# Two layers in flight in every stretch: two arenas in place of a loop with single ends

### What is the reference?

```python
def _L0_cond_ref(x, c, ...):                      # B, L, D = 4, 512, 256
    cc = silu(c)
    params = ...                                  # five quantised linears on cc, wa0 to wa4
    s_msa, sc_msa, g_msa, s_mlp, sc_mlp, g_mlp = jnp.split(params, 6, axis=1)
    mx = layernorm(x) * (1 + sc_msa[:, None, :]) + s_msa[:, None, :]
    i = bitlinear(mx, wi, ni)                     # rmsnorm, 8-bit rounding per token, ternary weight
    f = sigmoid(bitlinear(mx, wf, nf))
    i = silu(i) * (1 - f)
    o = hgrn_scan(i, f)                           # h[t] = f[t] * h[t-1] + i[t]
    g = bitlinear(mx, wg, ng)
    o = rmsnorm(o, gn, 1e-05) * silu(g)
    x = x + g_msa[:, None, :] * bitlinear(o, wo, no_)
    mlp_in = layernorm(x) * (1 + sc_mlp[:, None, :]) + s_mlp[:, None, :]
    return x + g_mlp[:, None, :] * hgrn_mlp(mlp_in, wm1, nm1, wm2, nm2)   # hidden 1024, gate and value

def _L1_cond_ref(x, c, ...):
    c6 = silu(c) @ Wc + bc
    sh_msa, sc_msa, g_msa, sh_mlp, sc_mlp, g_mlp = jnp.split(c6, 6, axis=-1)
    xm = modulate(ln(x), sh_msa, sc_msa)
    q, k, v = xm @ Wq + bq, xm @ Wk + bk, xm @ Wv + bv      # 16 heads of 16
    w = softmax(einsum('bqhc,bkhc->bhqk', q / 16, k))
    x = x + g_msa[:, None, :] * (einsum('bhqk,bkhc->bqhc', w, v) @ Wo + bo)
    xm2 = modulate(ln(x), sh_mlp, sc_mlp)
    return x + g_mlp[:, None, :] * (gelu(xm2 @ W1 + b1) @ W2 + b2)

x = _L0_cond_ref(x, cond_1024, ...)
x = _L1_cond_ref(x, cond_1024, ...)
```

### What was edited?

The loop is gone. Four stretches follow each other, each with two layers in flight: L0(0) with L0(1), L0(2) with L1(0), L0(3) with L1(1), L1(2) with L1(3). SBUF is laid out as two arenas. `a_arena` holds the ternary weights and the tiles of one L0 instance, and in the last stretch an L1 instance. `b_arena` holds the second L0 instance in the first stretch, and from then on an L1 instance. In the last stretch the L1 instance in `a_arena` has one pair of PSUM banks for its scores and one bank for values; the one in `b_arena` has two pairs and one bank. L1's weights lie where the raw ternary weights lay, and are loaded once those are signed. Each engine has its own order string in each stretch, and the generators yield at more places. `x2`, `gate1` and `c6col` are doubled.

```diff
-            with pe.Fori(0, B - 1) as b:
-                in_turn(layer0_tensor(pe, b + 1), layer1_tensor(pe, b), order=BOTH)
-            in_turn(layer1_tensor(pe, B - 1))
+            in_turn(a0["tensor"](pe, 0), a1["tensor"](pe, 0), vectors_tensor(pe), order=FIRST["tensor"])
             pe.wait_ge(consts_in, N_CONSTS)
+            pe.wait_ge(pool_consts, POOL_CONSTS)
+            in_turn(a0["tensor"](pe, 1), b0["tensor"](pe, 0), order=SECOND["tensor"])
+            in_turn(a0["tensor"](pe, 2), b0["tensor"](pe, 1), order=THIRD["tensor"])
+            in_turn(b0["tensor"](pe, 2), b1_["tensor"](pe, 0), order=LAST["tensor"])
...
+        a0 = first_layer("a", a_tiles(a_arena, A_AT), *a_in[0], 5)
+        a1 = first_layer("b", a_tiles(b_arena, C_WORDS), *a_in[1], 2)
+        b0 = second_layer("c", b_tiles(b_arena), 0, 2)
+        b1_ = second_layer("d", b_tiles(a_arena), 5, 1)
...
+        def second_layer(tag, tiles, first_bank, slots):
...
+            l1 = Slots([own(f"l1_filled{i}") for i in range(slots)], [own(f"l1_freed{i}") for i in range(slots)], L1_JOBS)
+            values_bank = psum[:, first_bank + 2 * slots, :]
+            def pair(job):
+                s = l1.slot(job)
+                return psum[:, first_bank + 2 * s:first_bank + 2 * s + 2, :]
...
-BOTH = "1110011111011100000111010101010101010101011010110101"
-FIRST = "01" * 22
+LAST = {
+    "tensor": "1011011011001100011011110010100001010011100010001010101010101010011010101010101010011000100010001100"
+              "010001010010110101101101000111111101101100000101101010010010110101111111",
+    "vector": "001110101111010011110101010001000001010000001000101111001111110011",
...
+}
...
+        def freed_a0(v):
+            for job in ("mo2", "hT3", "mo3"):
+                a0["l0"].wait_read(v, job, 2)
+            v.nop().then_inc(b1_["slot_freed"][0], 1)
...
+def carved(arena, at, shape, dt):
+    n = int(np.prod(shape))
+    words = n * (4 if dt == F32 else 2) // 4
+    x = arena[:, at:at + words]
...
+    return x, at + words
```

### What does the profiler show before the change?

One profiled execution on the slowest core, in us unless ns is written; L12 is line 12 of the kernel. 1 busy time (PEld: TensorE's weight loads), 2 busy tenths in 40 slices (PEclk: granted clock), 3 DMA queues, 4 the chain that ended last, 5 costly groups with the idle time before them and its releaser, 6 DMA issues.

```text
span 803.5 us, 9256 instructions
## 1 busy us (share of the span) xinstructions
PE 496.4 (62%) x2758; PEld 268.2 (33%) x2770; DVE 493.6 (61%) x1120; ACT 329.9 (41%) x499; POOL 188.6 (23%) x229
## 2 busy tenths in 40 slices
PE   2221231664767758846777588466775894778486
PEld 1221120132431233724412337243123363512336
DVE  2788868785874687558646875587477754601401
ACT  3974052210458624104596241045862510388120
POOL 2120422444202125333011253330111523000100
PEclk9999975775879999969799999697998997779789
DMA  9971502003000000030000000300000001000000
GB/s 354 406 241 53 179 0 80 2 0 80 1 2 1 1 1 1 2 107 1 2 1 1 0 1 2 106 1 2 1 1 0 1 1 39 0 2 1 0 1 26
DMA packets 23964, 34.18 MB, mean 43 GB/s; under 512 B 8545, under 2 KB 20442, under 8 KB 23650
## 3 DMA queue, kind: packets, MB, share of 16 engines
q1 hardware_dynamic: 23864, 33.43, 12.3%
q10 hardware_dynamic: 42, 0.01, 0.0%
HBM read 31.29 MB, written 2.15 MB: 42 GB/s over the span
## 4 chain that ended last, share of the span: by engine, by line
PE 34%; DVE 25%; issue 15%; ACT 10%; POOL 5%; SPq 1%; DVEq 0%; DMA 0%; POOLq 0%; ACTq 0%; PEldq 0%
PE banks L1087 7%; ACT Pr L1647 6%; PE banks L954 5%; PE banks L1034 4%; PE banks L1096 3%; PE banks L908 3%; PE banks L1071 2%; DVE umax L1180 2%; PE banks L1022 2%; PE banks L825 2%; PE banks L935 2%; PE banks L945 1%; DVE bn L1144 1%; DVE U L1186 1%; DVE mx L1166 1%
## 5 line engine op out<-in xcount | busy, mean ns | idle before, releaser
L1647 ACT ACTIVATE Pr<-banks 128x1024 f32<-128x1024 f32 x128 | 120.7, 1031 | 24.6 <-PE banks L1022 24.4
L1022 PE MATMUL banks<-Qst,Kst 64*128 64x512 f16 x256 | 51.6, 426 | 42.0 <-ACT Pr L1647 30.9
L1034 PE MATMUL banks<-Pr,Va 128*32 128x512 f32 x512 | 72.9, 655 | 0.0
L1524 ACT ACTIVATE junk<-mx 128x256 bf16<-128x256 f32 x48 | 19.4, 404 | 112.2 <-DVE mx L1166 106.3
L1087 PE MATMUL banks<-xT,W 128*128 128x512 f32 x128 | 61.0, 630 | 4.2 <-DVE xT L1370 4.2
L1454 DVE COPY Kst<-banks 128x512 f32<-128x512 f32 x16 | 11.0, 688 | 81.8 <-PE banks L1034 81.8
L1096 PE MATMUL banks<-W,Pr 128*128 128x256 f32 x256 | 57.0, 380 | 1.4 <-issue 1.4
L954 PE MATMUL banks<-Wqkv,xT 128*128 128x512 f32 (+1 forms) x128 | 52.2, 571 | 9.2 <-DVE xT L1370 7.8
L908 PE MATMUL banks<-wm_q,qT 128*128 128x512 bf16 x120 | 39.9, 455 | 27.7 <-DVE qT L1190 16.3
L1758 POOL TENSOR_TENSOR Z<-Z,n_nm 128x1024 f32<-128x1024 f32 x16 | 37.7, 2354 | 67.2 <-DVE Z L1330 67.2
L1096 PEld LDWEIGHTS banks<-W,Pr 128*128 128x128 f32 x256 | 47.9, 190 | 8.4 <-issue 2.2
(11 more groups left out here) (229 smaller groups left out, 1083.4 us busy)
## 6 DMA issues: line engine op xcount, KB each, us to landing
big<-in_L_cond_wa SPq DMA_DIRECT2D x6, 1536.0 KB, 20.1
mod<-params_scratch SPq DMA_DIRECT2D x4, 768.0 KB, 5.0
Pr<-in_L_cond_wm SPq DMA_DIRECT2D x1, 2048.0 KB, 16.5
xin<-in_x SPq DMA_DIRECT2D x4, 512.0 KB, 4.4
W<-in_L_cond_W SPq DMA_DIRECT2D x2, 1024.0 KB, 9.2
out<-x SPq DMA_DIRECT2D x4, 512.0 KB
stage<-in_L_cond_wa SPq DMA_DIRECT2D x1, 1792.0 KB, 7.3
stage<-in_L_cond_wa SPq DMA_DIRECT2D x1, 1536.0 KB, 12.7
```

Of the source, the lines that this page charges most:

```text
L1022: last = pe.matmul(pair(job)[:, e, :], Kst[rows, GH // 2 * g + p, k * P:(k + 1) * P], Qst[rows, GH // 2 * g + p, :], start=True, stop=True)
L1034: last = pe.matmul(obank[2 * DH * j:2 * DH * (j + 1), :], Va[:, 2 * kp + a, GH * g + j, :], Pr[:, n % 2, 2 * a + j // 2, j % 2, :], start= ...
L1647: act.activation(Pr[:, n % 2, j, :, :], pair(job), ACT.Exp).then_inc(l1.freed(job), 1)
```

### How fast was the old version?

| | |
|---|---|
| time, median of 3 runs | 809.5 us (807.94 to 809.79) |
| profiled execution | 805.27 us, span 803.5 us |
| PE matmul busy | 496.4 us (62%) |
| DVE busy | 493.6 us (61%) |
| ACT busy | 329.9 us (41%) |
| POOL busy | 188.6 us (23%) |
| mean granted TensorE clock | 0.859 |

### What happened to the run time?

The edit saved 8.2% of the run time.

The kernel takes 741.36 us (740.77 to 743.22, 4 runs) where the kernel before takes 808.72 us (806.26 to 809.79). The ratio is 0.918, with a 95% interval of 0.915 to 0.921. The profiled execution has a span of 739.0 us against 803.5. The forecast was 774 us with a range of 748 to 801, so the direction was right and the gain was nearly twice the forecast one.

The account below looks back on a forecast made before the run. No engine was taken as full over the whole span; each stretch had its own limit, DVE for the L0 pair and PE for the L1 pair. 78 + 172 + 2 * 157 + 205 = 769 us of span, about 774 us device time, range 748 to 801.

Parts of the forecast that it names:

- The other three terms of the span: Span outside the two turns: first 78 us unchanged, L0 pair 172 us, L1 pair 205 us.
- The turns that stay: Two middle stretches, one layer of each kind: finer separate orders fill some PE idle time, 157 in place of 162 us each.
- The first pair: L0(0) with L0(1): DVE work of 152 us is the floor; at 88 to 90% busy, 172 us.
- The last pair: L1(2) with L1(3): 190 us of PE, less if its clock is higher; taken as 205 us.
- About 4 us more as device time than as span: Whole kernel: timed runs add about 4 us to the 769 us span, giving 774 us.
- The instance with a single pair of PSUM banks for its scores must wait for each exponential: L1 pair: that instance waits for each exponential before its next scores; ACT's 66 us for the pair don't limit.
- The rival: Like layers collide: L0 pair 188 us, L1 pair 225, turns stay 162, sum 815 us; slower by over 0.3%: chance 0.07.

### Why was the prediction wrong?

The prediction said 774 us with a range of 748 to 801; measured were 741.4. It gave 34.5 us of span, and the change took 64.5. The term that was mis-sized is that of the two stretches that still hold one L0 and one L1: it is off by 21 of the 30 us. The other three terms of the span are off by 1, 5 and 3 us.

**The main cause.** The time fell by 67 us for two reasons of about equal size: a better order of the instructions in the two stretches that still hold one L0 and one L1, and a second layer in flight where one ran alone. With the old order put back in these two stretches alone, and all else as in the new kernel, the kernel took 775.5 us in place of 741.4. That is 34 us: 13.6 and 13.4 us in the two stretches, and 7.1 us in the last one, which then starts later on its critical loads. The two stretches fell from 324.2 to 293.0 us in all; the 4 us that the order does not explain are about what the hardware loops cost. Of the other half, L0 alone, one turn and L1 alone took 108.3 + 155.6 + 137.4 = 401.3 us, and the two pairs of like layers take 167.0 + 202.0 = 369.0 us, part of which is again the earlier start that the new order gives to the last stretch.

**The turns that stay take 157 us each in place of 162.** This is the step that failed. They take 146 and 147 us, so it accounts for 314 - 293 = 21 of the 30 us of span by which the sum was off. I had allowed the new orders a gain of 5 us a turn, out of some 50 us in which PE idles, with no row that sizes it. The old turn did hold the room: PE was busy for 111.6 of 160.6 us, and DVE for 107.4. The part of the change that I treated as a detail, the order strings, was half of its gain.

**The first pair takes 172 us, as DVE has 152 us of work and gets to 88 or 90%.** It takes 167. The share was right: 147.7 of 167 us is 88%. The work was 4 us less than I added up from stretches of the kernel before. One of these was cut 7 us too early, but that is not the reason: with the cuts at the true ends the same sum gives 84.8 + 104.9 - 36.7 = 153.0 us. Why DVE's busy time is less than its parts stays open.

**The last pair takes 205 us, from 190 us of PE.** It takes 202, by two errors against each other, so that this near hit is luck. PE is busy for 163.7 us, not 190, and for 81% of the stretch, not 93%. The granted clock is 0.91, a mean between the levels of 1.2 and 2.4 GHz, where it was 0.82 in the L1 that ran alone. With the two layers of this pair one after the other it was 0.83 and 0.78, and the same products took 102.5 + 89.6 = 192 us. So the pair fills PE's idle time, and its products are also 28 us shorter. The Trainium skill (TensorE: Matmul & The Clock Gate, Part 1: The HAM clock gate) says that the throttled state is the default and that activity releases it. These rows go that way, as the granted clock is higher in the stretch where PE is busy for 81% of the time than where it is busy for 64%. Not every row does: in the weights block the clock is 1.00 with PE busy for 18.9 of 77 us.

**About 4 us more as device time than as span.** The profiled run of the new kernel took 740.8 us with a span of 739.0, so this term was 1.8 us.

**The instance with a single pair of PSUM banks for its scores must wait for each exponential.** True in part for that layer by itself, and nearly harmless in the pair: PE waits 21.1 us for its exponentials, at 18 of 32, when the layers run one after the other, and 3.8 us when both are in flight.

**The rival: pairs of like layers collide on the same engine, 815 us.** They don't. With both pairs run one layer after the other the kernel took 881.9 us: the first pair grew from 167 to 211 us and the last from 202 to 299. The engine that both layers want, DVE in the first pair and PE in the last, is busy for 88% and for 81% of the time with both in flight.

**What is not the cause.** The kernel before with its hardware loops written out took 805.3 us beside 809.8, so the loops explain about 4 us (1 to 6). The doubled buffers explain next to nothing: with them and the old order the two stretches took 159.6 and 160.4 us.

One blocked instruction is not the cause either. In an old turn DVE stood 15.2 us in front of its copies of the attention's values out of PSUM, and in a new one 1.9 us. The Trainium skill (PSUM — Partial Sum Buffer, Engine vs sequencer instructions) calls the queues of ScalarE, VectorE and GpSimd strict FIFO. The trace of the kernel before agrees: POOL had written the scale that DVE's next step of L0 reads at 416.2 us, and that step started at 418.7 us, right behind the copy that DVE had waited 7.4 us for. But with the old order kept and these copies alone moved later, three of the four nearly to the places that the new order gives them, the kernel took 793.7 us, 18 us more than with the old order whole. DVE's wait halved from 16.6 to 8.4 us, and PE then waited 11.7 us for the bank that the copy frees. (3 of the 18 us lie in the first stretch, which this edit leaves as it was.) And with the new order in one half of a turn and the old one in the other, the turns took 152.8 and 153.6 us, 6.8 us gained by either half, although DVE still waited 12.8 us for these values in one of them and 3.9 us in the other.

So the gain is spread over the turn, and it did not come by moving DVE's copies alone. The new order on one whole engine beside the old ones on the others was not tried, so how it is shared among the engines stays open. So does how much of the gain of the two pairs is due to their own orders.

### What carries over to other kernels?

Where two programs are merged into one stream per engine and no engine is near full, the merge order is a lever of its own. Here PE was busy for 70% of the old turn and DVE for 67%, and a better order took 13.5 us out of 160, over a quarter of the time in which PE idled. Price it from that idle time, not as a detail beside a structural change. The longest wait of a list shows that the order is poor, not which instruction to move: the orders of the engines fit each other, and one moved alone can cost more than it gives. And cut the stretches of a profile at the true end of the work before building a sum on them.

### What did the runs show of the hardware?

The granted clock goes with the length of the same products: PE's 882 to 884 matmuls of two L1 layers took 163.7 us at a mean clock of 0.91, and 192.2 us at 0.83 and 0.78. A sum of TensorE's busy times that are taken from a stretch with idle gaps and a lower clock overstates what the same products take in a fuller one.

Hardware loops over three turns on four engines, and over two on SyncE, cost about 4 us of 809.8 in all (1 to 6).
